# Graph attention layer on one core: slot copies on two DMA queues, and a count of landed gather blocks

### What does this kernel compute?

```python
    def _L0_gnn_ref(node_features, edge_indices, edge_features, W_node, W_edge, a):
        import jax, jax.numpy as jnp
        import numpy as np
        N_NODES, N_EDGES = (6250, 75000)
        NODE_DIM, EDGE_DIM = (128, 64)
        H, HD = (4, 32)
        num_nodes = node_features.shape[0]
        num_edges = edge_indices.shape[1]
        h = (node_features @ W_node.T).reshape(num_nodes, H, HD)
        e = (edge_features @ W_edge.T).reshape(num_edges, H, HD)
        src, tgt = (edge_indices[0], edge_indices[1])
        h_src = h[src]
        h_tgt = h[tgt]
        att_in = jnp.concatenate([h_src, h_tgt, e], axis=-1)
        att = jnp.sum(att_in * a, axis=-1)
        att = jnp.where(att > 0, att, 0.2 * att)
        m = jnp.maximum(jax.ops.segment_max(att, tgt, num_segments=num_nodes), 0.0)
        ex = jnp.exp(att - m[tgt])
        ones = jnp.ones((num_edges,), node_features.dtype)
        deg = jax.ops.segment_sum(ones, tgt, num_segments=num_nodes)
        denom = jax.ops.segment_sum(ex, tgt, num_segments=num_nodes) + (num_edges - deg)[:, None] * jnp.exp(-m)
        w = ex / denom[tgt]
        h_prime = jax.ops.segment_sum(w[:, :, None] * h_src, tgt, num_segments=num_nodes)
        return h_prime.reshape(num_nodes, H * HD)
    edge_index = jnp.stack([src, dst])
    h = jnp.maximum(_layernorm(x, axis=-1), 0.0)
    x = x + _L0_gnn_ref(h, edge_index, edge_attr_64, L0_gnn_W_node, L0_gnn_W_edge, L0_gnn_a)
    return x
```

### What was edited?

- The copies of a half are split by batch: batch 0 (8 slots) is issued by SyncE, batch 1 by ScalarE, the latter behind the exponentials for the next group's first half and at the end of ScalarE's iteration for the second. Each batch has its own semaphore (`slots_copied0`, `slots_copied1`), and VectorE and Pool wait for both.
- Gathers count on 16 semaphores, one for each of 16 successive blocks of 8 tiles, where they were 4. In the middle of each block Pool waits for the block before it to have landed and adds one to `blocks_landed`. A copying engine waits for that one counter against one register value, where it waited for four semaphores against four.
- The register values are loaded ahead of the waits for the buffer; the rows that hold them are made anew in the front. Pool loads reuse values every 4 blocks, two for each block.
- PE runs all batches of `sums(g, 0)` before the second half of the next group's target scores.

```diff
--- before.py
+++ after.py
@@ -34,7 +34,7 @@
 TROW = P + 2
 RING = 32
 BLK = 8
-READY = 4
+LANES = 16
 BATCH = 8
 NB_TILES = -(-N_TILES // BLK)
 BEYOND = 1024
@@ -90,7 +90,7 @@
         block_1h = sb("block_1h", [P, NS], bf16)
         first_ind = sb("first_ind", [P, NG], f32)
         rows_i = sb("rows_i", [97, NS], i32)
-        block_row, place_row, ready_row, reuse_row = rows_i[0:1, :], rows_i[32:33, :], rows_i[64:65, 0:READY * (NS // BATCH)], rows_i[96:97, 0:NS // BLK]
+        block_row, place_row, ready_row, reuse_row = rows_i[0:1, :], rows_i[32:33, :], rows_i[64:65, 0:NS // BATCH], rows_i[96:97, 0:2 * (NS // BLK)]
         flag_row = sb("flag_row", [HEADS, 2, 2, P + 1], f32)
         ident = sb("ident", [P, P], f32)
         ident_b = sb("ident_b", [P, P], bf16)
@@ -138,7 +138,8 @@
         in_vals += 3 * N_BLOCKS * HEADS // 2
 
         s_ea = [sem(f"eattr_loaded{q}") for q in range(2)]
-        s_g = [sem(f"tiles_gathered{q}") for q in range(READY)]
+        s_g = [sem(f"tiles_gathered{q}") for q in range(LANES)]
+        s_landed = sem("blocks_landed")
         FRONT = 2 * BLK
 
         def eattr_of(t):
@@ -152,7 +153,11 @@
         def gather(t):
             nc.gpsimd.indirect_dma_start(
                 out=ring[:, t % RING, :], out_offset=None, in_=table,
-                in_offset=bass.IndirectOffsetOnAxis(ap=src_i[:, t:t + 1], axis=0)).then_inc(s_g[t // BLK % READY], 16)
+                in_offset=bass.IndirectOffsetOnAxis(ap=src_i[:, t:t + 1], axis=0)).then_inc(s_g[t // BLK % LANES], 16)
+
+        def block_landed(pool, k):
+            pool.wait_ge(s_g[k % LANES], 16 * BLK * (k // LANES) + 16 * min(BLK, N_TILES - k * BLK))
+            pool.sem_inc(s_landed, 1)
 
         with ExitStack() as stage:
             def ssem(name):
@@ -313,6 +318,8 @@
                         pool.wait_ge(s_rows[q], 16 * (N_NODE_GROUPS // 2))
                     pool.wait_ge(s_src, 16)
                     for t in range(FRONT):
+                        if t == BLK + BLK // 2:
+                            block_landed(pool, 0)
                         gather(t)
                     pool.wait_ge(s_set, 20)
 
@@ -465,24 +472,22 @@
                     for n, (c0, c1) in enumerate(QUADS):
                         dve.wait_ge(s_bps, n + 1)
                         V.tensor_scalar(block_1h[:, c0 * P:c1 * P], b5[:, 0:(c1 - c0) * P], pcol[:, 0:1], None, ALU.is_equal).then_inc(s_bout, 1)
-                    link(V.tensor_scalar(ready_base[64:65, :], iota[64:65, 0:TB], -1.0, 512.0, ALU.add, ALU.mult))
-                    ready = ready_row.rearrange("p (b q) -> p b q", q=READY)
+                    link(V.tensor_scalar(ready_base[64:65, :], iota[64:65, 0:TB], -1.0, float(P // BLK), ALU.add, ALU.mult))
                     dve.wait_ge(s_lag_ps, 1)
                     for n, (c0, c1) in enumerate(QUADS):
                         b0, b1 = c0 * P // BATCH, c1 * P // BATCH
-                        V.tensor_tensor(ready[:, b0:b1, :], LAG_BANK[n][64:65, BATCH - 1:(c1 - c0) * P:BATCH].unsqueeze(2).broadcast_to((1, b1 - b0, READY)),
-                                        iota[64:65, P + 32:P:-BLK].unsqueeze(1).broadcast_to((1, b1 - b0, READY)), ALU.add).then_inc(s_ready, 1)
+                        V.tensor_scalar(ready_row[:, b0:b1], LAG_BANK[n][64:65, BATCH - 1:(c1 - c0) * P:BATCH], float(P + BLK), None, ALU.add).then_inc(s_ready, 1)
                     dve.wait_ge(s_ready, NQ)
-                    link(V.tensor_scalar(ready_row, ready_row, 5, 7, ALU.logical_shift_right, ALU.logical_shift_left))
+                    link(V.tensor_scalar(ready_row, ready_row, 3, None, ALU.logical_shift_right))
                     by_chunk = ready_row.rearrange("p (c x) -> p c x", c=TB)
-                    link(V.tensor_tensor(by_chunk, by_chunk, ready_base[64:65, :].unsqueeze(2).broadcast_to((1, TB, READY * P // BATCH)), ALU.add))
-                    link(V.tensor_scalar(ready_row, ready_row, 16.0 * BLK, None, ALU.max))
-                    part = (NB_TILES - 1) % READY
-                    full = (NB_TILES - 1) // READY * BLK + N_TILES - (NB_TILES - 1) * BLK
-                    link(V.tensor_scalar(ready[:, :, part], ready[:, :, part], 16.0 * full, None, ALU.min))
+                    link(V.tensor_tensor(by_chunk, by_chunk, ready_base[64:65, :].unsqueeze(2).broadcast_to((1, TB, P // BATCH)), ALU.add))
+                    link(V.tensor_scalar(ready_row, ready_row, 1.0, float(NB_TILES), ALU.max, ALU.min))
                     dve.wait_ge(s_lag_row, NQ + 1)
                     link(V.tensor_scalar(place_row, place_row, RING - 1, None, ALU.bitwise_and))
-                    link(V.tensor_scalar(reuse_row, reuse_row, 3, 7, ALU.logical_shift_right, ALU.logical_shift_left))
+                    reuse = reuse_row.rearrange("p (k q) -> p k q", q=2)
+                    link(V.tensor_scalar(reuse[:, :, 0], reuse[:, :, 0], float(BATCH), None, ALU.add))
+                    link(V.tensor_scalar(reuse_row, reuse_row, 4, 7, ALU.logical_shift_right, ALU.logical_shift_left))
+                    link(V.tensor_scalar(reuse[:, :, 1], reuse[:, :, 1], 16.0 * BATCH, None, ALU.max))
                     dve.wait_ge(s_parts, 2)
                     dve.wait_ge(s_last, 1)
                     V.memset(acc[:, 0:in_acc], 0.0)
@@ -559,7 +564,7 @@
                         act.wait_ge(s_lag_ps, 1)
                         for n, (c0, c1) in enumerate(QUADS):
                             S.copy(place_row[:, c0 * P:c1 * P], LAG_BANK[n][32:33, 0:(c1 - c0) * P]).then_inc(s_lag_row, 1)
-                        S.copy(reuse_row, bank[4][96:97, 0:NS // BLK]).then_inc(s_lag_row, 1)
+                        S.copy(reuse_row.rearrange("p (k q) -> p k q", q=2), bank[4][96:97, 0:NS // BLK].unsqueeze(2).broadcast_to((1, NS // BLK, 2))).then_inc(s_lag_row, 1)
 
                     act.dma_start(wn, w_node).then_inc(s_w, 16)
                     for j in range(2):
@@ -714,7 +719,7 @@
         x_out = x.rearrange("p (g n) -> g p n", n=FLAT)
         out_g = out.rearrange("p (g n) -> g p n", n=FLAT)
         s_again = {g: sem(f"x_again{g}") for g in x_again}
-        s_copied = sem("x_copied_to_out")
+        s_xcopied = sem("x_copied_to_out")
         COPY_AT = [NG - 12 + 2 * n for n in range(ADDED)]
 
         E_BANK, SLOT_BANK, WORK_BANK = bank[0], bank[1], bank[5]
@@ -735,7 +740,7 @@
             s_fl = [ssem(f"flags_loaded{r}") for r in range(2)]
             names = ("sel_cast tgt_ps tgt_t te zs edge_ps edge_out edge_turned edge_t onehot oht tgt_slot_ps tgt_slot target_ps iota z lrelu att fwd rmax ends ends_t ends_row "
                      "fcont mfwd mbase mrun cfirst ends_back cols keys keys_t same first_eq last_eq from_first rm1 from_last mx m arg_t arg "
-                     "ex enm drop drop_diag drop_ps carry alpha scaled vals_h vals_ex vals sum_ps added copied").split()
+                     "ex enm drop drop_diag drop_ps carry alpha scaled vals_h vals_ex vals sum_ps added").split()
             s = {n: ssem(n) for n in names}
 
             class Group:
@@ -753,6 +758,19 @@
             NB = len(BATCHES)
             PAIRED = GS // SPAN * SPAN
             s_place = ssem("places_made")
+            s_copied = [ssem(f"slots_copied{b}") for b in range(2)]
+
+            def slot_batch(h, b, engine):
+                n = 2 * h + b
+                _, landed = nc.values_load_multi_w_load_instructions(
+                    ready_row[:, n:n + 1], engines=[engine], min_val=1, max_val=NB_TILES)
+                _, places = nc.values_load_multi_w_load_instructions(
+                    place_row[:, n * BATCH:(n + 1) * BATCH], engines=[engine], min_val=0, max_val=RING - 1,
+                    skip_runtime_bounds_check_because="the front masks the places with the ring's length less one")
+                return landed[0], places
+
+            def slot_copy(eng, h, b, j, place):
+                eng.dma_start(halves[:, h % 3, b * BATCH + j, :], ring[:, ds(place, 1), :].rearrange("p o r -> p (o r)")).then_inc(s_copied[b], 16)
 
             def weighted(g, a):
 
@@ -780,27 +798,17 @@
             with nc.Block() as block:
                 @block.sync
                 def _(sp):
-                    def copies(h, batches=range(GS // BATCH)):
+                    def copies(h):
+                        landed, places = slot_batch(h, 0, mybir.EngineType.SP)
                         if h >= 3:
                             sp.wait_ge(s["vals"], h - 2)
                         elif h == 2:
                             sp.wait_ge(s["edge_ps"], AHEAD)
-                        for b in batches:
-                            n = h * (GS // BATCH) + b
-                            if n >= READY:
-                                _, ready = nc.values_load_multi_w_load_instructions(
-                                    ready_row[:, n * READY:(n + 1) * READY], engines=[mybir.EngineType.SP], min_val=16 * BLK, max_val=16 * BLK * -(-NB_TILES // READY))
-                            else:
```

(63 more changed lines are left out.)

### What did one profiled run look like?

How to read it: one execution, slowest core, us unless ns; L and a number is a source line. 1 busy time by engine, 2 the same in 40 slices (tenths; PEclk the granted TensorE clock), 3 DMA queues, 4 the chain that set the end, 5 groups by cost and what they waited for, 6 DMA issues and landing times. The chain is left out here.

```text
span 2156.8 us, 31212 instructions
## 1 busy us (share of the span) xinstructions
PE 1162.2 (54%) x7326; PEld 947.6 (44%) x7327; DVE 1522.1 (71%) x3585; ACT 171.4 (8%) x484; POOL 1554.4 (72%) x1632
## 2 busy tenths in 40 slices
PE   5564655455455555465555555555555655444542
PEld 5413444344344444353444435444444535444432
DVE  8717777666676765776667667777767767777778
ACT  4400000000000000000000000000000000000002
POOL 6577777777777777777777777777777777777730
PEclk9876777667767777676676777767776777666666
DMA  6576665555556555565656556666656666555544
GB/s 206 148 224 191 170 169 167 164 160 161 164 164 173 166 175 157 162 182 155 180 166 171 161 166 187 164 178 171 181 159 173 172 183 163 142 144 141 146 138 154
DMA packets 341323, 361.05 MB, mean 167 GB/s; under 512 B 58637, under 2 KB 290989, under 8 KB 334871
## 3 DMA queue, kind: packets, MB, share of 16 engines
q1 hardware_dynamic: 289959, 251.35, 36.6%
q0 software_dynamic: 50304, 107.57, 22.4%
q10 hardware_dynamic: 880, 0.13, 0.0%
HBM read 229.63 MB, written 18.57 MB: 115 GB/s over the span
## 5 line engine op out<-in xcount | busy, mean ns | idle before, releaser
L153 POOL DMA_INDIRECT gath<-node_table,src_i x1563 | 1509.1, 966 | 498.7 <-issue 490.1
L972 PEld LDWEIGHTS bank<-vals,onehot 128*128 128x128 f32 x3288 | 717.7, 285 | 22.1
L969 PE MATMUL bank<-block_1h,zero_b 128*128 128x411 bf16 x519 | 246.6, 475 | 883.0 <-DVE acc L1248 502.2
L972 PE MATMUL bank<-vals,onehot 128*128 128x137 f32 x3288 | 716.2, 379 | 0.0
L1248 DVE TENSOR_TENSOR acc<-acc,bank 128x411 f32 x622 | 333.3, 536 | 236.4 <-PE bank L972 118.6
L969 PEld LDWEIGHTS bank<-block_1h,zero_b 128*128 128x128 bf16 x519 | 63.7, 123 | 903.2 <-DVE acc L1248 509.7
L1091 DVE TENSOR_TENSOR onehot<-bank,rel_s 128x2048 f32<-128x2048 f32 x104 | 237.1, 2280 | 0.0
L1209 DVE TENSOR_TENSOR vals<-gath,bank 128x2048 f32<-128x2048 f32 (+1 forms) x103 | 234.3, 2275 | 0.2 <-ACT bank L1040 0.2
L1116 DVE TENSOR_TENSOR zs<-gath,te 128x128 f32<-128x128 f32 x52 | 19.9, 382 | 224.8 <-DMA gath<-gath 224.7
L923 PE MATMUL bank<-eattr,w_eatt 128*32 128x512 f32 x368 | 172.1, 611 | 2.3 <-DMA eattr<-edge_attr_in 1.0
L1097 DVE TENSOR_SCALAR onehot_t<-onehot_t,pcol 128x2048 bf16<-128x2048 bf16 x104 | 79.9, 768 | 49.8 <-DMA onehot_t<-slot_keys 49.8
(11 more groups left out here) (219 smaller groups left out, 1045.6 us busy)
## 6 DMA issues: line engine op xcount, KB each, us to landing
gath<-gath SPq DMA_DIRECT2D x1664, 66.0 KB
onehot_t<-slot_keys SPq DMA_DIRECT2D x104, 512.0 KB
eattr<-edge_attr_in SPq DMA_DIRECT2D x46, 1024.0 KB
gath<-node_table,src_i POOLq DMA_INDIRECT x1563
node_table<-onehot SPq DMA_DIRECT2D x14, 462.0 KB, 4.1
gath<-x_in SPq DMA_DIRECT2D x14, 448.0 KB, 4.9
edge_scores<-edge_out SPq DMA_DIRECT2D x49, 64.0 KB
gath<-edge_attr_in SPq DMA_DIRECT2D x3, 1024.0 KB, 6.5
```

The costliest lines, as they stand in the source:

```text
L153: nc.gpsimd.indirect_dma_start(out=ring[:, t % RING, :], out_offset=None, in_=table, in_offset=bass.IndirectOffsetOnAxis(ap=src_i[:, t:t + ...
L969: T.matmul(into[:, 0:SPAN * ACC], zero_b[:, :], block_1h[:, 0:SPAN * ACC], start=True, stop=False)
L972: last = T.matmul(at, onehot[:, a, j, :], weighted(g, a)[:, j, :], start=not wide, stop=j == BATCHES[b][-1])
```

### How long did it take before?

| what | value |
|---|---|
| time, median of 3 runs | 2154.37 us (2153.91 to 2160.13) |
| the profiled execution's own time | 2158.63 us |
| its span | 2156.8 us |
| Pool busy | 1554.4 us, 72% |
| VectorE busy | 1522.1 us, 71% |
| PE busy | 1162.2 us, 54% |
| ScalarE busy | 171.4 us, 8% |

### What was expected?

The prediction took Pool's indirect gathers to bound the loop, leaving only the tail to shorten. Tail -9, Pool's added work +6 and fewer reuse waits -2 made -5 us, so 2149 us, range 2136 to 2168.

### Faster or slower?

Slower: a run takes 1.8% more time than it did.

| | before | after |
|---|---|---|
| median time, 8 runs of each | 2157.19 us | 2196.68 us |
| range of the runs | 2153.88 to 2160.82 us | 2192.16 to 2202.91 us |
| span of the profiled execution | 2156.8 us | 2194.4 us |
| starts of the first and the last gather | 81.5 and 2071.3 us | 81.4 and 2112.3 us |
| last gather's start to the end of the span | 85.5 us | 82.1 us |

The change made the kernel slower: the ratio is 1.0183, with a 95% interval of 1.0167 to 1.0199. These are lines of the page after; the last two answer to the earlier trace rows and have its columns.

The account below looks back on a forecast made before the run.

Parts of the forecast that it names:

- Pool bounds the loop, quicker copies in mid-run are worth nothing: Loop over 52 groups: 1563 gathers of 966 ns on Pool set the pace; quicker copies only make VectorE wait for gathers.
- Landing is announced later, which the ring's 32 tiles absorb: Gather ring: landing is announced about 3 us later than before, and the ring's 32 tiles absorb it.
- The landing wait in mid-block doesn't stall, as a gather lands within 2.7 us and four gathers give over 5: Pool, mid-block: last gather's packets are gone under 2.7 us after its start; four gathers give over 5 us, so no stall.
- A wait and an increment cost 0.03 us a block, or 0.15 at worst, in Pool's own time: Pool, 196 blocks: one more wait and increment each, priced at 0.03 us a block, 6 us in all; rival 0.15 or more.
- The strongest way to the other side: Pool: wait and increment break back-to-back issue, 0.15 us or more a block, 30 us, giving 2173 us; slower given 0.21.
- Two queues bring the last groups' pitch from 35.9 to about 32.1 us, worth 8 to 10 us: Tail: sixteen copies take about 5 us on two queues, not 14.1 on one; 8 to 10 us off over last groups.
- -9 + 6 - 2 = -5 us: Whole kernel: tail gain -9, Pool's added waits and increments +6, fewer reuse waits -2, so 5 us faster, 2149 us.
- fewer reuse waits give back 2 us: Pool: fewer reuse waits give back perhaps 2 us.

### Why was the prediction wrong?

The prediction was 2149 us, with a range of 2136 to 2168; the kernel took 2196.68, against 2157.19 before.

**The main cause** is where ScalarE's copies stand in its program. Half of the slot copies were put behind two of its other instructions: the scale-factor exponential (`alpha`) and the copy of the slot targets (`tgt_slot`) out of PSUM. So the second batch of the next group's first half was out 22.1 us after the start of a group's scores (`zs`), where SyncE had had it out after 14.6 us (medians of 51 groups: 22.4 and 15.3), and the ring places that it reads came free that much later. Pool, which issues gathers back to back and sets the pace, stood before the first gather of a block: seven long waits, 24 us in all, that were not there before and were gone once the copies stood ahead of the exponential. With the copies split but landing awaited as before, the kernel took 2204.1 us; with ScalarE's copies moved ahead of those two instructions (and of an occasional copy to `edge_t`), and nothing else, it took 2156.7: 47 us from the order alone. In the kernel as changed the same two moves are worth 21 us (2196.7 to 2175.8).

**The second cause** is the count of landed blocks. With ScalarE's copies moved ahead, taking the count out gave the other 19 us (2175.8 to 2156.7), and with all copies on SyncE it cost 17 us (2175.4 against 2158.2 us). In the kernel as changed, with its copies late, taking it out gave nothing: the time rose from 2196.7 to 2204.1 us. So the two costs do not add. Where the count cost 19 and 17 us, 16 and 8 us of the gaps that it adds are Pool's wait in mid-block, and 4 and 10 us stand at block starts. In the kernels with the count and without the late copies, all waits there after 180 us stand at every fourth block, where Pool loads eight reuse values; without the count the same loads leave no gap over 0.35 us after 180 us. Why the count brings them out was not tried apart.

Point by point:

- *Pool bounds the loop, quicker copies in mid-run are worth nothing.* The first half is right: the gaps between Pool's gathers account for the loss. The second half was not tested: in every kernel VectorE waited longer for copies, 236 to 286 us, than the 225 us before.
- *Landing is announced later, which the ring's 32 tiles absorb.* This step failed, and it failed the forecast, for the term of late ring places stood at nothing. It reckoned with a later announcement and not with later copies, and it didn't follow one batch through ScalarE's order. That the copies stand behind `alpha` was in the diff, and the trace before had `alpha` 14.7 us after the scores, just when SyncE had all its copies out. With some 5 us for eight copies an estimate from these rows has them out 20 us after the scores at the earliest; it could have been worked out. The kernel before showed no wait for ring places in the steady state, but a wait of zero doesn't tell how many us of room there are: 4.5 us of lateness were absorbed when the copies stood ahead of `alpha`, 7 were not behind it. The waits at block starts grew by 32 us.
- *The landing wait in mid-block doesn't stall, as a gather lands within 2.7 us and four gathers give over 5.* Failed. The 2.7 us came from one gather. The median of 196 blocks was like it, 2.7 us before and 2.8 after, but beside a load of 1024 KB (`eattr`) the median was 5.4 us before and 5.5 after. The longest took 7.5 us: with its last gather started at 556.84 it held Pool's fifth gather of the next block until 565.11, while 1.5 MB of loads were issued and the DMA engines were 93% busy. All in all these waits were 14 us. The Trainium skill, page "Perfetto Trace Analysis", section "DMA Instruction — SWDGE (GPSIMD)", says that the profiler's end of such an instruction is the end of descriptor generation and not of the movement of data. The trace agrees: the instruction lasted 0.94 us, and the data were down 7.5 us after its start.
- *A wait and an increment cost 0.03 us a block, or 0.15 at worst, in Pool's own time.* Wrong in both sizes. Where nothing has to be waited for, the gap with both in it is the same 0.31 us as any other (median of the fifth gathers, before and after). The strongest way to the other side, a wait and an increment that cost 30 us by themselves, therefore had the wrong mechanism: the danger was in what is waited for.
- *Two queues bring the last groups' pitch from 35.9 to about 32.1 us, worth 8 to 10 us.* Half right. The last group alone has 32.8 us, with no wait for copies. The group before it kept 35.8 us, because ScalarE's batch started 11.2 us after the VALS write that freed its buffer, behind the copy of the slot targets, where SyncE's started 0.4 us after. With the copies ahead of it the last two pitches were 33.0 and 32.1 us. The tail gained 3.4 us, not 9, and no kernel gained over 5.
- The sum was -9 + 6 - 2 = -5 us. Measured in the traces: -3.4 for the tail, 0 for the instructions, +14 for landing, +32 at block starts, -5 for somewhat shorter gathers, which differ as much between kernels that leave them alone: +37.6 us. That fewer reuse waits give back 2 us shows nowhere.

That ScalarE's instructions hold back what stands behind them agrees with the Trainium skill, page "PSUM — Partial Sum Buffer", section "Engine vs sequencer instructions", by which its queue is strictly first in, first out. Here `alpha` ended at 728.73 and the copies followed at 730.12, although SyncE had been filling the same half buffer since 707.31. Put ahead of `alpha`, they started 5.4 us before it (725.22 and 730.66).

### What carries over to other kernels?

Before transfers are moved to an engine with little to do, follow one of them through that engine's program: what stands ahead of it, when that is released, and who waits for the place that the transfer frees. An engine that is 8% busy can still be the last to get there. A wait that is given to the engine that sets the pace is priced by the slowest case of what it waits for, read where the DMA engines are full, and not by one case; and two such waits on one engine need not add up, so try them crossed.

### What did the runs show of the hardware?

- A semaphore wait that is already met and a semaphore increment on Pool between two indirect DMAs left the gap at 0.31 us: they cost nothing that the trace shows (medians of 195 gaps each).
- From the start of a block's last gather to its landing it took 2.8 us in the median of 196 blocks, 5.5 us in the median of the 45 beside a load of 1024 KB, and 7.5 us at most.
- Pool's stalls for landing and for ring places replaced each other: taking out 14 us of the former raised the latter by 18 us (97.4 to 115.1), and the kernel got no faster (2196.7 to 2204.1 us).
- Eight copies of 66 KB took ScalarE or SyncE 5.0 to 5.4 us to issue in the rows shown here; SyncE alone needed 12.9 and 14.1 us for sixteen, with register loads and waits between them.
